# Norms and score bounds computed in the projections, attention output kept in SBUF, row sums in two PSUM banks

## What was changed

The squares and their sums move into the projections: ScalarE squares each stored tile of kr, kn, qr and qn, and one matmul with a selecting matrix (`sel`, `selr`) adds a head's sums into its own rows of one bank, so one `reduce_max` a block serves all heads. All bounds are finished at the end of the projections in `P["negc"]`. The order of the groups changes: each rope group is followed by the nope and value groups of its two heads, and the query weights are ordered rope first. In attention the row sums have two banks and no copy, the output is written to `P["X"]` in SBUF, where o_proj reads it, and head 0 is loaded in four parts.

```diff
 # phase_projections
-        groups += [("kr", b, f) for f in range(8)]
-        for f in range(NH):
-            groups += [("kn", b, f), ("v", b, f)]
+        for p in range(NH // 2):
+            groups += [("kr", b, p)] + [(k, b, 2 * p + e) for e in range(2) for k in ("kn", "v")]
     for i in range(2 * OWN):
-        groups += [("qb", i, f) for f in range(12)]
+        groups += [("qr", i, f) for f in range(4)] + [("qn", i, f) for f in range(8)]
...
-        return {n0 + (2 + 5 * t if b < OWN else 2 + 2 * t): 4 * (b + 1) + t for t in range(4)} if b + 1 < NTB else {}
+        return {n0 + KLC + (QLC if b < OWN else 0) + 10 * t: 4 * (b + 1) + t for t in range(4)} if b + 1 < NTB else {}
...
             # PE
+                    lhsT, src = (selr[:, 112 - 16 * h:240 - 16 * h], sqr[f & 1]) if kind[1] == "r" else (sel[:, 120 - 8 * h:248 - 8 * h], sq[f & 1])
+                    pe.matmul(ss_ps[:], lhsT, src[:], start=(n == round_first[r]), stop=(n == round_last[r]),
+                              skip_group_check=True)._wait_ge(*sqd.at(act_n[n + 1])).then_inc(*nm_mm.one())
...
             # kl, ql and kr groups: the sum of squares of the group before, now within the group
+                            if dc == 8 and n and kinds[n - 1] in ("kl", "ql"):
+                                sumsq(n - 1)
...
-                    if n and kinds[n - 1] in ("kl", "ql"):
-                        sumsq(n - 1)
+                    for x in norms_after[n]:
+                        norm(x)
...
             # ACT
+                        act.activation(to[:], src[:], AF.Square)._wait_ge(*ev.at(dve_n[n + 1])).then_inc(*sqd.one())
...
             # DVE, at the end of a round
+                        dve.reduce_max(nmx[:, r:r + 1], ss_ps[:], AX.X)._wait_ge(*nm_mm.at(nm_n[round_last[r]] + 1)).then_inc(*nmx_d.one())

 # phase_attention
-        r_ps = enter(nc.psum_tensor("r_ps", [128, 512], F32))
-        nm_ps = enter(nc.psum_tensor("nm_ps", [128, 512], F32))
+        r_ps = [enter(nc.psum_tensor(f"r_ps{i}", [128, 512], F32)) for i in range(2)]
...
+                def load_first(Z):
+                    own = slice(Z * 512, (Z + 1) * 512)
+                    def pair(t):
+                        return t.rearrange("p (e t) -> p e t", e=2)[:, :, own]
+                    sp.dma_start(out=pair(kTn[0][:]), in_=pair(W["kTn_s"].ap()[0:128, :])).then_inc(*first_in[Z].land())
+                    sp.dma_start(out=qTn[0][:, own], in_=W["qT_s"].ap()[0:128, own]).then_inc(*first_in[Z].land())
+                    sp.dma_start(out=pair(kTr[0][:]), in_=pair(W["kTr_s"].ap()[0:128, :])).then_inc(*first_in[Z].land())
+                    sp.dma_start(out=qTr[0][0:64, own], in_=W["qT_s"].ap()[2048:2048 + 64, own]).then_inc(*first_in[Z].land())
+                    for o in (0, NT // 2):
+                        sp.dma_start(out=vtiles(0)[:, o + 4 * Z:o + 4 * Z + 4, :], in_=W["v_s"].ap()[0, :, o + 4 * Z:o + 4 * Z + 4, :]).then_inc(*first_in[Z].land())
...
-                load(0)
+                load_first(0)
                 sp.dma_start(out=mask_sb[:]..., in_=W["dmask"]...)
-                for h in range(NH):
-                    if h + 1 < NH:
-                        load(h + 1)
-                    ...  # stores of astage to attnT_s
+                for Z in range(1, MYB):
+                    load_first(Z)
+                for h in range(1, NH):
+                    load(h)
...
             # PE
-                    if j == 0 and x:
-                        pe.wait_ge(*rr_d.at(x))
                     if j == 0 and x >= 2:
-                        pe.wait_ge(*ast_d.at(4 * (x - 1)))
+                        pe.wait_ge(*at_d.at(4 * (x - 1)))
...  # norm(h, c), square, norm_max, bound, minus_bound and copy_sum leave the block
             # DVE
-                    dve.reciprocal(rinv[:, c], rrow[:, c])._wait_ge(*rr_d.at(x + 1)).then_inc(*ri_d.one())
+                    dve.reciprocal(rinv[:, c], r_ps[x & 1][:, c])._wait_ge(*pv_mm.at(last_step(x))).then_inc(*ri_d.one())
+                    dve.tensor_tensor(P["X"][:, o:o + 128], av_ps[x & 1][:, c], rinv[:, c], ALU.mult)._wait_ge(*ri_d.at(4 * x + k + 1)).then_inc(*at_d.one())

 # phase_o_proj
-                    sp.dma_start(out=X[...], in_=W["attnT_s"]...).then_inc(*at_in[b].land())
```

More of the change, by code:

```diff
@@ L127, in phase_projections @@
         sq_n.append(sq_n[-1] + (k in ("kl", "ql")))
-    v_n = [0]
-    for k in kinds:
-        v_n.append(v_n[-1] + (k == "v"))
+    norms_after = [[] for _ in range(N + 1)]
+    for n, (k, b, f) in enumerate(groups):
+        if k in ("kr", "kn"):
+            p = f if k == "kr" else f // 2
+            norms_after[at[("kr", b, p + 1)] if p < NH // 2 - 1 else at[("kl", b + 1, 0)] if b + 1 < NTB else NKV].append(n)
+        elif k in ("qr", "qn"):
+            norms_after[n + 1].append(n)
+    order = [n for ns in norms_after for n in ns]
+    nm_n = {n: i for i, n in enumerate(order)}
+    round_of = {n: groups[n][1] + (NTB if kinds[n] in ("qr", "qn") else 0) for n in order}
+    round_last = {round_of[n]: n for n in order}
+    round_first = {round_of[n]: n for n in reversed(order)}
+    max_after = {m: round_of[n] for m in range(N + 1) for n in norms_after[m] if round_last[round_of[n]] == n}
+    NR = NTB + 2 * OWN
+    n_store = [n for n, k in enumerate(kinds) if k in ("kr", "kn")]
     def ln_slots(b):
         n0 = at[("kl", b, 0)]
-        return {n0 + (2 + 5 * t if b < OWN else 2 + 2 * t): 4 * (b + 1) + t for t in range(4)} if b + 1 < NTB else {}
+        return {n0 + KLC + (QLC if b < OWN else 0) + 10 * t: 4 * (b + 1) + t for t in range(4)} if b + 1 < NTB else {}
     take = {}
@@ L166, in phase_projections @@
         ones_m = enter(nc.sbuf_tensor("pones_m", [128, 128], BF16))
+        sel = enter(nc.sbuf_tensor("sel", [128, 248], BF16))
+        selr = enter(nc.sbuf_tensor("selr", [128, 240], BF16))
+        sqr = [enter(nc.sbuf_tensor(f"sqr{i}", [128, 512], BF16)) for i in range(2)]
+        nmx = enter(nc.sbuf_tensor("nmx", [128, NR], F32))
+        cb = enter(nc.sbuf_tensor("cb", [128, 8], F32))
         x_t = [x_all[:, i * D:(i + 1) * D] for i in range(2)]
         qlb = [x_all[:, 0:QLC * 256].bitcast(BF16), lnT[0][:, 0:QLC * 512], lnT[1][:, 0:QLC * 512]]
+        cbh = sqr[0][:, 0:2 * NH * OWN].bitcast(F32)
         qbw = [qaw[:, 0:QLC * QL], kvaw[:, 0:QLC * QL]]
@@ L241, in _ @@
                                      in_=vst[s & 1][:].rearrange("p (h d) -> p h d", h=NH))._wait_ge(*sqd.at(act_n[n + 1])).then_inc(*v_out[s & 1].land())
[L242 to L243 removed]
+                    elif kind in ("qr", "qn"):
+                        if (kind, f) == ("qr", 0) and b and b + 2 < 2 * OWN:
                             ql_load(b + 2)
                         hf, tb = divmod(b, OWN)
[L246 removed]
+                        row = hf * 8 + f if kind == "qn" else NH + hf * 4 + f
+                        sp.dma_start(out=W["qT_s"].ap()[row * 128:(row + 1) * 128, tb * TB:(tb + 1) * TB],
                                      in_=qst[f & 1][:])._wait_ge(*ev.at(dve_n[n + 1])).then_inc(*q_out[f & 1].land())
@@ L279, in sumsq @@
                     x = sq_n[n]
-                    if f == 0 and x:
-                        pe.wait_ge(*rms.at(rms_count(b, 2) if kind == "ql" else rms_count(b, 0)))
+                    if f == 0 and kind == "ql":
+                        pe.wait_ge(*rms.at(rms_count(b, 2)))
+                    elif f == 0 and b:
+                        pe.wait_ge(*nmx_d.at(b))
                     pe.matmul(ss_ps[:], ones_m[:], sq[x & 1][:], start=(f == 0), stop=(f == (KLC if kind == "kl" else QLC) - 1),
@@ L292, in turn_rstd, with norm @@
                     tm.then_inc(*tok_mm.one())
-                pe.wait_ge(*const_d.at(2))
+                def norm(n):
+                    kind, b, f = groups[n]
+                    r = round_of[n]
+                    h = f if kind[0] == "k" else f + (8 if kind == "qn" else 4) * (b // OWN)
+                    if n == round_first[r]:
+                        if kind[0] == "k":
+                            pe.wait_ge(*rms.at(rms_count(b + 1, 0)))
+                        else:
+                            pe.wait_ge(*nmx_d.at(r))
+                    lhsT, src = (selr[:, 112 - 16 * h:240 - 16 * h], sqr[f & 1]) if kind[1] == "r" else (sel[:, 120 - 8 * h:248 - 8 * h], sq[f & 1])
+                    pe.matmul(ss_ps[:], lhsT, src[:], start=(n == round_first[r]), stop=(n == round_last[r]),
+                              skip_group_check=True)._wait_ge(*sqd.at(act_n[n + 1])).then_inc(*nm_mm.one())
+                pe.wait_ge(*const_d.at(8))
                 for g in range(4):
@@ L342, in _ @@
                         turn(turn_at[n])
+                for x in norms_after[N]:
+                    norm(x)
+                pe.matmul(ss_ps[:, 0:NH * OWN], C["ones_ff"][:], cbh, start=True, stop=True, skip_group_check=True)._wait_ge(*cb_d.at(3 + OWN)).then_inc(*cb_mm.one())
             @block.scalar
@@ L355, in copy_lnT, with n_of_square @@
```

(156 more changed lines are left out.)

114 lines of the change are left out of this document (29 added, 85 removed).

## The program it belongs to

```python
x = x + attn(layernorm(x))          # x: (4, 4096, 2048) f32
x = x + ffn(layernorm(x))

def attn(h):                        # 16 heads, 128 nope + 64 rope, v 128
    q = rmsnorm(h @ q_a_w) @ q_b_w              # lora 1536
    kv_raw = h @ kv_a_w                         # 512 latent + 16*64 rope
    kv = rmsnorm(kv_raw[..., :512]) @ kv_b_w    # k_nope, v
    scores = q @ k.T / sqrt(192), causal
    return softmax(scores) @ v @ o_w
# ffn: row-wise quantised input, relu(x1)**2 * x3 (5632 wide), rmsnorm, quantised, @ w2
```

## Where the time went without the edit

| what | value |
|---|---|
| time, median of 3 runs | 4659.85 us (lowest 4659.62) |
| the profiled execution: its own time, and its span | 4656.71 us, 4655.2 us |
| busy share PE, DVE, ACT, POOL | 90%, 39%, 28%, 2% |
| projections end / last score step ends (span) | about 1172 us / about 2481 us |
| FFN matmuls, L1038 and L1044, 2816 each | 639.7 and 636.5 us busy: 0.227 us for one |
| norm matmuls in attention, L607, L608, L611, L612 | 128, 128, 64, 64; 151.0 us busy |
| their waits for VectorE's maxima (nmax), L607 and L611 | 23.5 and 4.0 us |
| first score matmul | 1346.3 us |

### Its profile

The page is one execution under the profiler, slowest core; times in us unless marked ns, Lnnn a source line. Parts: engine busy times, 40 slices in busy tenths (PEclk is TensorE's granted clock), DMA queues, the critical chain, the costliest instruction groups (busy, mean ns, idle before and its releaser), DMA issues. The chain is left out here.

```text
span 4655.2 us, 53288 instructions; the slowest of 8 cores (4633.3 to 4655.2 us)
## 1 busy us (share of the span) xinstructions
PE 4169.8 (90%) x20411; PEld 1950.2 (42%) x20411; DVE 1803.4 (39%) x3109; ACT 1289.6 (28%) x1672; POOL 77.4 (2%) x146
## 2 busy tenths in 40 slices
PE   4899899799029999999996889999999999999999
PEld 2344444344004444444443444444444444444444
DVE  2333344122015555555652553222222222743420
ACT  1222233100015555555552333222222222100000
POOL 0000000000100000000000000000000000000000
PEclk9899999899559999999998999999999999999999
DMA  9533444522995211211205321222222222477765
GB/s 184 114 98 98 122 119 117 143 95 78 150 129 97 68 66 34 68 67 41 68 34 159 125 107 46 56 59 62 55 56 56 61 60 56 143 257 244 242 227 182
DMA packets 248666, 493.35 MB, mean 106 GB/s; under 512 B 83819, under 2 KB 178215, under 8 KB 226855
## 3 DMA queue, kind: packets, MB, share of 16 engines
q1 hardware_dynamic: 195655, 270.78, 18.0%
q0 software_dynamic: 27424, 126.89, 15.9%
q10 hardware_dynamic: 25344, 92.29, 5.9%
HBM read 466.81 MB, written 149.95 MB: 132 GB/s over the span
## 5 line engine op out<-in xcount | busy, mean ns | idle before, releaser
L592 ACT ACTIVATE probs<-sc_ps,negc 128x1024 bf16<-128x1024 f32 (+3 forms) x640 | 628.8, 987 | 497.6 <-PE sc_ps L628 496.3
L1038 PE MATMUL f_ps<-X,w_sb 128*128 128x512 bf16 x2816 | 639.7, 380 | 2.4 <-PEq L790 2.4
L1044 PE MATMUL f_ps<-X,w_sb 128*128 128x512 bf16 x2816 | 636.5, 379 | 0.0
L627 PE MATMUL sc_ps<-qTn,kTn 128*128 128x512 bf16 (+3 forms) x1280 | 435.7, 348 | 0.2 <-ACT probs L592 0.2
L628 PE MATMUL sc_ps<-qTr,kTr 128*128 128x512 bf16 (+3 forms) x1280 | 435.6, 348 | 0.0
L1038 PEld LDWEIGHTS f_ps<-X,w_sb 128*128 128x128 bf16 x2816 | 276.3, 98 | 338.1 <-issue 9.2
L1044 PEld LDWEIGHTS f_ps<-X,w_sb 128*128 128x128 bf16 x2816 | 275.5, 98 | 332.3
L644 PE MATMUL av_ps<-probs,vh 128*128 128x512 bf16 (+3 forms) x1280 | 340.1, 347 | 79.4 <-DVE rrow L708 40.2
L1128 DVE TENSOR_TENSOR g_t<-u_t,f_ps 128x512 bf16<-128x512 f32 x176 | 121.0, 688 | 700.5 <-PE f_ps L1044 700.4
L316 PE MATMUL pr_ps<-lnT,kvaw_sb 128*128 128x512 bf16 x1536 | 344.8, 382 | 3.4 <-ACT lnT L354 2.1
L650 PE MATMUL r_ps<-probs,ones_m 128*128 128x512 bf16 (+3 forms) x1280 | 340.0, 347 | 0.0
(11 more groups left out here) (147 smaller groups left out, 3835.7 us busy)
## 6 DMA issues: line engine op xcount, KB each, us to landing
ow_sb<-w_s ACTq DMA_DIRECT2D x176, 512.0 KB, 4.7
w_sb<-w POOLq DMA_DIRECT2D x44, 1024.0 KB, 7.9
x_all<-x_nat SPq DMA_DIRECT2D x32, 1024.0 KB, 5.7
w_s<-w2w POOLq DMA_DIRECT2D x44, 512.0 KB, 168.8
g_s<-g_t SPq DMA_DIRECT2D x176, 128.0 KB, 1.7
gl<-g_s POOLq DMA_DIRECT2D x44, 512.0 KB, 6.2
kTn_s<-kst SPq DMA_DIRECT2D x128, 128.0 KB, 2.1
v_s<-vst SPq DMA_DIRECT2D x32, 512.0 KB, 4.2
```

The costliest lines, as they stand in the source:

```text
L592: act.activation(probs[s % NPR][:].rearrange("p (c n) -> p c n", c=2)[:, :, 0:N], sc_ps[s & 1][:].rearrange("p (c n) -> p c n", c=2)[:, :, ...
L627: pe.matmul(o, kTn[e][:, k], qTn[e][:, q], start=True, stop=False, skip_group_check=True)
L1038: mm = pe.matmul(ps[2 * (n % 3)][:], w[:, dc * 128:(dc + 1) * 128], X[:, dc * MYT + b * 512:dc * MYT + (b + 1) * 512], start=(dc == 0), st ...
L1044: mm = pe.matmul(ps[2 * (n % 3) + 1][:], w[:, 2048 + dc * 128:2048 + (dc + 1) * 128], X[:, dc * MYT + b * 512:dc * MYT + (b + 1) * 512], s ...
```

## Forecast, written ahead of the run

TensorE was taken to bound both touched stages, standing still behind transfers between them. The terms, 174 us added and 176 removed, summed to no change: 4655 us expected, range 4560 to 4725.

## On the chip

The kernel now needs 1.6% more time.

The changed kernel takes 4737.9 us where the kernel before takes 4659.85: the ratio is 1.0165, with a 95% interval of 1.0136 to 1.0195. It is slower, by less than 2%, and outside the forecast range.

The account below looks back on a forecast made before the run.

Parts of the forecast that it names:

- The projections, forecast +84: Up to the end of the projections: 288 norm matmuls add 63 us, the bounds 6, the later second q_b load 15.
- The gap before attention, forecast +80: Before attention: head 0's 1 KB rows pay by count during the weight conversion, losing the early start, +75 us, plus 5.
- The rest of attention, forecast -127: In attention: norm matmuls (79 us), row-sum copy wait (40) and norm-maximum waits (18) go; mask waits may cost 10.
- The 360 norm matmuls: In attention, outside the gap: these matmuls are removed, saving 79 us.
- the row-sum copies: In attention: TensorE's wait for the row-sum copy is removed, saving 40 us.
- the norm maxima: In attention: TensorE's waits for the norm maximum are removed, saving 18 us.
- masks behind reciprocals: In short blocks of attention: masks standing behind reciprocals may cost 10 us.
- o_proj, forecast -39: Before o_proj: the reload of the attention output is removed, saving 39 us.
- The moved weight load: Second q_b load, behind the last rope group, meets the query factor loads: the 29 us stop becomes about 45, +15.
- The named way to slower: Query stores, 128 rows each, keep meeting the moved weight load; TensorE stops for its length and the later gap, 4765 us.

## Review

### Why the prediction was wrong

The forecast was no change, 4655 us; measured were 4737.9, 1.65% slower. The main cause: the new order of the matmul groups puts the LayerNorm work of the next token block in front of groups of four matmuls (0.9 us each), and TensorE waits for it. The kernel before with the new order alone, without any norm work in the projections, took 4783.2 us where it took 4654 to 4683 beside it (most near 4658): about 125 us more, nearly all of it in the seven token blocks that have a next block to normalise.

- **The projections, forecast +84, measured +187: the step that failed.** The sum had 63 us for 288 norm matmuls (those that sum the squares), 6 for the bounds and 15 for the weight load that moves. The matmuls were sized rightly: 12 query groups went from 31.1 to 33.7 us, 0.22 us a norm. The order of the groups was priced at nothing, though the diff moved the slots of the LayerNorm work from groups of 3.5 us to the rope group just ahead of groups of 0.9 us. VectorE's 2.9 us of statistics and 1.3 us of normalising then stand before the next evictions and before the turn, in which TensorE transposes the normalised tokens. In blocks 0 to 6, which grew by 148 us in all, TensorE waited 25 times for these tokens, some 2.4 us each, and in blocks 4 to 6 also 4.6 us each for the RMSNorm factor of the latent. Of the 148 us 73 are idle time of TensorE, 37 the norm matmuls of these blocks, and 38 are matmuls that took longer, beside mean granted clocks of 0.90 to 0.99 where five of the seven blocks had 1.00. With the LayerNorm work back among the long groups in blocks 0 to 3, blocks 1 to 3 came back by 10 to 11 us each and block 0 by 4, and the kernel by 32 to 39. That ScalarE computes the factor only after the LayerNorm roots queued ahead of it is told by the Trainium skill too, "PSUM — Partial Sum Buffer", Engine vs sequencer instructions: the queues of these engines are strictly first in, first out. The trace agrees: the factor starts at 792.07 us, right behind a root at 791.95, though the last sum that it needs was made at 786.57.
- **The gap before attention, forecast +80, measured +52: right in mechanism.** The step was that head 0, cut into rows of 1 KB, pays by its rows, 5.6 a microsecond, whatever their length, beside the background conversion of the weights, and that its second quarter would come only when the conversion ends. The packets of the two queues were 667 and 668 in 120 us before, and with rows of 1 KB 798 and 797 in 132 us. The first quarter, 960 rows, took 142 us and not 172, because 269 of them went in the first 10 us, while the conversion was still being issued; the sum had one rate for the whole. The mask took the 45 us forecast. The second quarter was in at 1634 us, 275 us after the projections, right behind the conversion's last packet at 1632; the forecast had that end at 293 us, read from a window (1450 to 1475 us before) in which loads of the next heads moved too, where the conversion's last data packet started 280 us after the projections. Loaded whole, 576 rows with four times the bytes arrived in 106 us, and the kernel took 4642.2 us, 96 less than with four parts. The Trainium skill, "DMA: Bandwidth & Descriptors", Queues, rings and completion order, says that a DMA engine goes round its queues packet by packet. This case's trace agrees as far as it can, with the counts above: by count, not by bytes. (A packet of the skill holds several descriptors, the trace counts rows, and no run shows where an engine changes queues.)
- **The rest of attention, forecast -127, measured -132.** The 360 norm matmuls, the row-sum copies (40.2 us of waits) and the norm maxima went as summed, but for the 18 us of the maxima, which the trace before gives as 16.6 (27.5 in all, 10.9 of them in head 0). The 10 us forecast for masks behind reciprocals did not come as waits for masks; TensorE waited 11.7 us in 15 waits for VectorE to write the attention output and free its bank. That the numbers agree is luck in part.
- **o_proj, forecast -39, measured -29** with the FFN. The reload's wait fell from 38.7 to 5.4 us.
- **The moved weight load, forecast +15, measured +9.** TensorE stopped for 37.7 us, where VectorE waited 41.6 us for the factors of the queries to be loaded, against 29.1 before at another place. The named way to slower, that the query stores would stretch this stop and the later gap to 4765 us, did not happen: the time came near that figure for another reason.

So 161 us were taken out of attention and o_proj, and 239 put in ahead of them. That the gap grew 28 us less than forecast hid part of the 103 us missed in the projections. Not separated by a run: blocks 4 to 6 have no query latent groups to put the work among, and how their idle time, 10 to 12 us more in each, splits between the tokens and the factor was read from the traces only; nor what blocks 0 and 3 kept with the LayerNorm work put back, 11.0 and 16.9 us over the kernel before where the norm matmuls are 5.3.

### What to carry to other kernels

When a diff reorders the groups of a software pipeline, work that hangs on group numbers moves with it: price what now stands in front of each short group on every engine in program order, before the added arithmetic. A slot of 4.2 us on VectorE is free beside groups of 3.5 us with slack and costs TensorE a stop beside groups of 0.9 us. The stops cost more than their length: here 37 us of 126 were matmuls that took longer behind them. And beside a large background transfer, count a load's rows before its bytes: cutting it finer to start sooner can make it arrive later, as head 0's first quarter did, 36 us later than the whole head.

### What the hardware showed

- With the conversion running, the loads' queue got one packet for each of the conversion's, whatever the rows: 523 to 515 with rows of 8 and 4 KB (head 0 whole, 1368 to 1464 us), 798 to 797 with rows of 1 KB (the change, 1370 to 1502), 303 to 304 while the mask's rows of 256 bytes moved (the change, 1502 to 1547). The turns came faster with short rows, 6.0 a microsecond against 5.4. Only in the first 10 us, before the conversion was fully issued, did the loads get ten for one (285 to 28).
- One wait of 4.6 us was followed by some 4 us of full TensorE work at clock 0.50; the waits' cost is more than their sum. In block 5 the idle time is 11.7 us, the norms 5, and the remaining 6 of 22.6 are slower matmuls. With the new order alone, blocks 0 to 6 had 89 us more idle time and 37 us more busy time for the same matmuls: TensorE was busy at the lower clock (0.50) for 78.5 us of them, before for 14.3. Half of these 64 us more, 32, is what the clock took.
